# Softmax denominators by DMA instead of selector matmuls and transposes

### Which function is being tuned?

```python
q = (src @ Wq + bq).reshape(Bb, Nn, h, dh).transpose(0, 2, 1, 3)
k = (src @ Wk + bk).reshape(Bb, Nn, h, dh).transpose(0, 2, 1, 3)
scores = jnp.einsum('bhid,bhjd->bhij', q, k) / np.sqrt(dh)
attn = jax.nn.softmax(scores, axis=-1)
out = jnp.zeros_like(q)
for r in range(Wv.shape[0]):
    v_r = (src @ Wv[r] + bv[r]).reshape(Bb, Nn, h, dh).transpose(0, 2, 1, 3)
    mask = (adj_matrix == r)[:, None]
    out = out + jnp.einsum('bhij,bhjd->bhid', attn * mask, v_r)
attn_out = out.transpose(0, 2, 1, 3).reshape(Bb, Nn, Dm) @ Wo + bo
x = _ln(src + attn_out, g1, beta1)
ff = jax.nn.gelu(x @ W1 + b1, approximate=False) @ W2 + b2
return _ln(x + ff, g2, beta2)
```

### What was edited?

The denominators of U (partitions 16, 48, 80 and 112) go by one DMA into a tile DEN of 128x64, VectorE takes the reciprocals there, a second DMA writes them to a scratch tensor `rows` in DRAM, and four more read each of its rows back, repeated over 32 partitions, into RB (the space of PM's first buffer). VectorE multiplies U by RB. The gather stands at the start of SyncE's program for the next graph, ahead of that graph's first loads; the store and the four loads stand in tick 5, and SyncE waits for the store between them. The selector matmuls, the repeating copies and the transposes are gone; the number of steps stays.

```diff
-    post = [("sm",)] + [("rb", gi) for gi in range(4)] + [("wo", half) for half in range(2)] + ln(2) + ff(1) + ln(3)
+    post = [("wo", half) for half in range(2)] + ln(2) + ff(1) + ln(3)
...
-        RCP = sb("RCP", [P, 16, 4])
+        DEN = sb("DEN", [P, N // 16])
+        RB = PM[:, 0, :, :]
...
+            def denominators(b):
+
+                sp.wait_ge(*at("u_done", b, 2))
+                sp.dma_start(DEN[:, :], U[DH:P:32, :, :]).then_inc(sems["den_in"], 16)
+
             def post(b, in_loop):
+                if not in_loop:
+                    denominators(b)
+                sp.wait_ge(*at("den_rcp", b, 1))
+                sp.dma_start(rows.rearrange("x (q n) -> (x q) n", q=32), DEN[:, :]).then_inc(sems["row_in"], 16)
+                sp.wait_ge(*at("row_in", b, 16))
+                for x in range(4):
+                    sp.dma_start(RB[32 * x:32 * x + 32, :, :].rearrange("p g n -> p (g n)"),
+                                 rows[x:x + 1, :].to_broadcast([32, 2 * N])).then_inc(sems["rb_in"], 16)
                 yield from idle(HEAD + 2 * LN + FF)
...
             def main(b, has_post, has_pre, has_gat):
+                if has_post:
+                    denominators(graph_of(b, -1))
                 load_am(b, 0, not has_post)
...
             def post(b, in_loop):
-                yield from idle(2)
-
-                act.wait_ge(*bank_read(b, ("sm",)))
-                act.wait_ge(*at("u_done", b, 2))
-                FA = AREAS["post"][0]
-                for gi in range(4):
-                    nc.scalar.copy(FA[:, gi, :].rearrange("p (a k) -> p a k", k=32),
-                                   RCP[:, 4 * gi:4 * gi + 4, :].rearrange("p a (h o) -> p (a h) o", o=1)
-                                   .to_broadcast([P, 16, 32])).then_inc(sems["rx_ready"], 1)
-                    yield
-                yield from idle(HEAD - 6)
+                yield from idle(HEAD)
...
             def post(b, in_loop):
-                yield
-                key = ("sm",)
-                dve.wait_ge(*bank_full(b, key))
-                nc.vector.reciprocal(RCP[:, :, :].rearrange("p a h -> p (a h)"), bank(key)[:, 0:64]).then_inc(free(key), 1)
-                yield from idle(3)
+                dve.wait_ge(*at("den_in", b, 16))
+                nc.vector.reciprocal(DEN[:, :], DEN[:, :]).then_inc(sems["den_rcp"], 1)
+                yield from idle(4)
+                dve.wait_ge(*at("rb_in", b, 16 * 4))
                 for gi in range(4):
-                    key = ("rb", gi)
-                    dve.wait_ge(*bank_full(b, key))
-                    nc.vector.tensor_tensor(U[:, gi, :], U[:, gi, :], bank(key)[:, :], ALU.mult).then_inc(free(key), 1)
+                    nc.vector.tensor_tensor(U[:, gi, :], U[:, gi, :], RB[:, gi, :], ALU.mult).then_inc(sems["un_ready"], 1)
                     yield
...
-                pe.wait_ge(*at("u_done", b, 2))
-                key = ("sm",)
-                for a in range(16):
-                    ins = nc.tensor.matmul(bank(key)[:, 4 * a:4 * a + 4], U[:, a // 4, a % 4 * P:(a % 4 + 1) * P], SEL[:, :],
-                                           start=True, stop=True)
-                ins.then_inc(full(key), 1)
-                yield from idle(3)
-                for gi in range(4):
-                    key = ("rb", gi)
-                    pe.wait_ge(*at("rx_ready", b, gi + 1))
+                yield from idle(8)
+                pe.wait_ge(*at("un_ready", b, 4))
+                for half in range(2):
+                    key = ("wo", half)
                     if not first_use(key):
                         pe.wait_ge(*bank_idle(b, key))
-                    for c in range(4):
-                        ins = nc.tensor.transpose(bank(key)[:, c * P:(c + 1) * P], AREAS["post"][0][:, gi, c * P:(c + 1) * P], IDF[:, :])
-                    ins.then_inc(full(key), 1)
-                    yield
-                yield
-                for gi in range(4):
-                    pe.wait_ge(*bank_read(b, ("rb", gi)))
-                for half in range(2):
-                    key = ("wo", half)
-                    pe.wait_ge(*bank_idle(b, key))
                     for g in range(2):
                         ins = nc.tensor.matmul(bank(key)[:, :], WO[:, g, :], U[:, 2 * g + half, :], start=(g == 0), stop=(g == 1))
```

More of the change, by code:

```diff
@@ L79, in bank_plan, with build @@
     return plan, used
-def build(nc, xT, adjT, gwt, mats, wv, wo, cols, bv, outT):
+def build(nc, xT, adjT, gwt, mats, wv, wo, cols, bv, outT, rows):
     nc.disable_value_cache = True
@@ L115, in build @@
         MEAN = sb("MEAN", [P, P])
-        SEL = sb("SEL", [P, 4])
         IDF = sb("IDF", [P, P])
@@ L215, in build @@
             ("rcp_ready", 2 * NT), ("whs_ready", 2 * NT), ("e_used", 2 * (NT - 1)),
-            ("pre_rs", 2), ("post_rs", 2), ("pre_ln", 4), ("post_ln", 4), ("rx_ready", 4),
+            ("pre_rs", 2), ("post_rs", 2), ("pre_ln", 4), ("post_ln", 4),
+            ("den_in", 16), ("den_rcp", 1), ("row_in", 16), ("rb_in", 16 * 4), ("un_ready", 4),
             ("p1_ready", 2), ("r1_ready", 2), ("p2_ready", 2), ("p3_ready", 2),
@@ L470, in _ @@
             nc.gpsimd.memset(IDB[:, :], 0.0).then_inc(pmade, 1)
-            nc.gpsimd.memset(SEL[:, :], 0.0).then_inc(pmade, 1)
-            pool.wait_ge(pmade, 7)
+            pool.wait_ge(pmade, 6)
             nc.gpsimd.affine_select(out=CEN[:, :], in_=CEN[:, :], compare_op=ALU.not_equal, fill=1.0 - 1.0 / F,
@@ L479, in _ @@
                                     base=0, pattern=[[-1, P]], channel_multiplier=1).then_inc(pmade, 1)
-            nc.gpsimd.affine_select(out=SEL[:, :], in_=SEL[:, :], compare_op=ALU.not_equal, fill=1.0, base=-DH,
-                                    pattern=[[-32, 4]], channel_multiplier=1).then_inc(pmade, 1)
             def ln(b, i, part):
@@ L551, in _ @@
             for k, name in enumerate(("a1s", "a2s")):
-                act.wait_ge(pmade, 11)
+                act.wait_ge(pmade, 9)
                 nc.scalar.activation(AREP[:, k, :], ZERO, ACT.Identity, bias=col(name)).then_inc(made, 1)
@@ L1063, in _ @@
             pe.wait_ge(w_in, 16 * NW)
-            pe.wait_ge(pmade, 11)
+            pe.wait_ge(pmade, 9)
             pe.wait_ge(dmade, 15)
@@ L1435 @@
     args.append(nc.dram_tensor("out_T", (B, F, N), F32, kind="ExternalOutput").ap())
+    args.append(nc.dram_tensor("rows", (4, 2 * N), F32, kind="Internal").ap())
     build(nc, *args)
```

### Where does the old version spend its time?

The page is one execution under the profiler, slowest core; times in us unless marked ns, Lnnn a source line. Parts: engine busy times, 40 slices in busy tenths (PEclk is TensorE's granted clock), DMA queues, the critical chain, the costliest instruction groups (busy, mean ns, idle before and its releaser), DMA issues.

```text
span 2312.2 us, 28449 instructions
## 1 busy us (share of the span) xinstructions
PE 1978.8 (86%) x9176; PEld 779.3 (34%) x9176; DVE 1752.0 (76%) x2088; ACT 1110.2 (48%) x1521; POOL 413.7 (18%) x159
## 2 busy tenths in 40 slices
PE   3676888898988988988898888989898998988997
PEld 1333322253224432244232542225322442243233
DVE  6575987888876778867878788777887778778761
ACT  2343446543653445635455345544465454633552
POOL 0002700064001610035100550006400130012000
PEclk8788879997998979989799888999899997988887
DMA  3115302141022300232020420213102210231000
GB/s 117 37 46 98 112 1 37 31 107 47 1 37 66 100 21 1 37 92 84 10 37 5 107 74 1 37 43 96 46 2 37 47 46 10 37 55 46 1 1 9
DMA packets 37756, 105.29 MB, mean 46 GB/s; under 512 B 5904, under 2 KB 6288, under 8 KB 37456
## 3 DMA queue, kind: packets, MB, share of 16 engines
q1 hardware_dynamic: 37584, 103.12, 18.4%
HBM read 73.35 MB, written 4.19 MB: 34 GB/s over the span
## 4 chain that ended last, share of the span: by engine, by line
issue 54%; PE 19%; POOL 11%; DVE 7%; DMA 6%; ACT 2%; POOLq 0%; DVEq 0%; SPq 0%; ACTq 0%
POOL NM L522 7%; PE pv L1301 6%; DMA AN<-in_adjT 6%; PE st L1293 4%; POOL M L515 3%; DVE MX L1005 3%; PE ms L1229 2%; PE st L1264 1%; DVE PM L1030 1%; DVE LP L879 1%; DVE LP L888 1%; PE ms L1165 1%; POOL PT L489 1%; PE ms L1209 1%; PE ms L1116 1%
## 5 line engine op out<-in xcount | busy, mean ns | idle before, releaser
L1030 DVE TENSOR_TENSOR PM<-PT,M 128x1024 f32<-128x1024 f32 x512 | 602.9, 1221 | 209.3 <-ACT PT L746 208.1
L1005 DVE TENSOR_REDUCE MX<-st 128x1 f32<-128x1024 f32 x512 | 609.0, 1219 | 159.8 <-PE st L1264 157.9
L746 ACT ACTIVATE PT<-st 128x1024 f32<-128x1024 f32 x512 | 496.2, 1020 | 292.1 <-PE st L1293 292.1
L1264 PE MATMUL st<-KS,QS 96*128 96x512 bf16 x1024 | 359.7, 455 | 127.7 <-DVE MX L1005 51.6
L489 POOL TENSOR_TENSOR PT<-PT,POW 128x8 f32<-128x8 f32 x32 | 59.0, 1844 | 1683.4 <-DVE PT L803 1683.4
L1293 PE MATMUL st<-QS,KS 99*128 99x512 bf16 x1024 | 298.2, 415 | 27.8 <-issue 20.0
L1301 PE MATMUL pv<-PM,VV 128*32 128x512 f32 x2048 | 276.0, 612 | 45.7 <-DVE PM L1030 45.7
L1229 PE MATMUL ms<-LP,WHS 128*128 128x512 f32 x512 | 251.9, 618 | 60.4 <-DVE WHS L898 59.1
L1301 PE MATMUL pv<-PT,VV 128*32 128x512 f32 x2048 | 278.5, 616 | 0.0
L654 ACT ACTIVATE LP<-LP,LMIN 128x1024 f32<-128x1024 f32 x128 | 147.0, 1149 | 181.9 <-DVE LMIN L888 181.9
L1264 PEld LDWEIGHTS st<-KS,QS 96*128 96x128 bf16 x1024 | 93.2, 108 | 374.0 <-DVE MX L1005 190.3
(11 more groups left out here) (146 smaller groups left out, 1806.9 us busy)
## 6 DMA issues: line engine op xcount, KB each, us to landing
AN<-in_adjT SPq DMA_DIRECT2D x64, 512.0 KB, 3.5
AM<-in_adjT SPq DMA_DIRECT2D x64, 512.0 KB, 3.4
QS<-QP SPq DMA_DIRECT2D x96, 128.0 KB, 5.3
KS<-QP SPq DMA_DIRECT2D x96, 128.0 KB, 5.5
XT<-in_xT SPq DMA_DIRECT2D x8, 512.0 KB, 3.6
out_T<-PM SPq DMA_DIRECT2D x8, 512.0 KB, 2.6
MAT<-in_mats SPq DMA_DIRECT2D x1, 1280.0 KB, 5.5
QS<-CR SPq DMA_DIRECT2D x48, 8.0 KB
```

Source lines behind the costliest of these rows:

```text
L746: nc.scalar.activation(PT[:, n % 3, 2 * pr:2 * pr + 2, :], st[pr][:, :, :], ACT.Exp).then_inc(sems["p_ready"], 1)
L1005: nc.vector.reduce_max(MX[:, g, t, h:h + 1], st[tick % 2][:, :, :].rearrange("p a n -> p (a n)"), AX.X).then_inc(sems["mx_read"], 1)
L1030: nc.vector.tensor_tensor(PM[:, n % 2, 2 * pr:2 * pr + 2, :], PT[:, n % 3, 2 * pr:2 * pr + 2, :], M1[:, t:t + 1, hs(it)].to_broadcast([P, ...
L1264: ins = nc.tensor.matmul(st[tick % 2][:, half, :], QS[0:KROWS, h, t * P:(t + 1) * P], KS[0:KROWS, h, hs(half)], start=True, stop=True)
```

### How long did it take before?

| | before |
|---|---|
| time, median of 3 runs | 2308.93 us (2307.37 to 2314.61) |
| profiled execution: its span | 2312.2 us |
| PE busy | 1978.8 us (86%) |
| DVE busy | 1752.0 us (76%) |
| ACT busy | 1110.2 us (48%) |
| POOL busy | 413.7 us (18%) |
| 512 KB adjacency load, issue to landing (median) | AN 3.5 us, AM 3.4 us |
| DMA | 105.29 MB, mean 46 GB/s |

### What happened to the run time?

The kernel now needs 1.1% more time.

The changed kernel takes 2337.36 us (median of 4 runs, 2333.08 to 2339.98) against 2309.32 us before: the ratio is 1.0111, with a 95% interval of 1.0091 to 1.013. It is slower by 1.1%, 28 us.

The account below looks back on a forecast made before the run. TensorE was taken as the bound in the next graph's first maxima ticks. About 4 us net per graph, 28 us for seven, less 3 us lost in the tail: 2309 - 28 + 3 = 2284 us, range 2255 to 2322.

Parts of the forecast that it names:

- The gain: First ticks of the next graph's maxima stage: removed selector matmuls (4.85 us) and transposes (2.4 us) save up to 7.2 us per graph.
- The price: Same ticks, seven graphs: the added transfers cost 2 us of VectorE stall and 1 us of later adjacency tile issue.
- The size of the broadcast: After the reciprocal: the 1 MB broadcast takes 5 us, estimated from the page's 3.5 us for a 512 KB load.
- The tail: After the last graph: new chain up to the output projection takes 13.4 us against 13.2 us; 3 us lost in all.
- The other 3 us: In the tail: idle TensorE may run its next matmuls at the lower clock, 3 us lost.
- The way to the other side: Maxima stages: broadcast queues behind input loads, tiles behind it; VectorE and ScalarE stall 10 us per graph; about 2333 us; slower 0.22.

### Why was the prediction wrong?

The main cause of the 28 us: the change puts a 1 MB broadcast on the DMA engines just when the next adjacency tile is due. The broadcast takes 6.75 us, for which VectorE waits, and it stretches the tile's load from 3.4 to 5.8 us, for which ScalarE and through it TensorE's feed-forward wait. The five row maxima there (ticks 9 to 14 of the next graph's maxima stage) go from 8.0 to 15.2 us. With the broadcast cut to 32 KB and everything else left, the kernel took 2310.26 us in place of 2337.36 us, no longer than before the change. With no transfer at all it took 2274.36 us. So the chain of transfers costs 63 us in all, 27 us by the bytes of the broadcast and 36 us by its steps and waits. The change lost because that is more than the removal won.

- **The gain, a step that failed.** The prediction valued the removed TensorE work at its full duration, 7.2 us per graph, because TensorE was busy 14.84 of 15.00 us and 17.80 of 18.00 us there. With the transfers left out altogether, the stages became 3.4 us shorter each. The selector matmuls (4.85 us) gave 3.5 us in ticks 0 to 9, and the rest of their time fits a wait that they had filled: without them TensorE waits 1.2 us for GpSimd's step of the layer norm. The transposes (2.4 us) gave nothing: ticks 9 to 14 took 8.6 us without them and 8.0 us with them; in one graph both took 8.1 us, the one without at a mean granted clock of 0.79, the other at 1.00. VectorE was busy throughout in both (8.00 of 8.00 us), so it was the bound in these ticks, which a window of 18 us had hidden (15.05 us busy). A busy engine showed that work would fit, not that taking it out would save its time.
- **The price, the step that failed most.** It was put at 2 us of VectorE stall and 1 us because SyncE issues the next tile later. Measured against the kernel without transfers it is 51.6 us over the seven stages (817.3 against 765.7), 7.4 us per graph where 3 us were forecast. VectorE's wait was 3.5 us in the graph looked at and 5.4 us on the mean of the seven. The tile was issued 2.2 us after GpSimd had freed its buffer (1310.76 against 1308.52 us), 1 us was charged; the store, for which SyncE was to be blocked, had landed by then, and the 2.2 us went into issuing the four broadcasts (1.92 us); what the prediction left out is that the tile then also loads more slowly, by 2.4 us, and that ScalarE's wait for it stops a second chain. With VectorE's wait taken away and all transfers kept, ticks 9 to 14 still took 13.9 us. In the last graph, where that second chain has no work, the same edit brought them from 15.6 to 8.1 us. So either wait alone costs most of the whole (VectorE's by that one graph), and mending one wins little: 10.3 us over the seven stages, 4.6 us of them in the last graph. The lower clock of TensorE in these ticks is not the main cause: in a graph where its mean was 0.64, the kernel without transfers took 8.9 us for them.
- **The size of the broadcast.** 5 us were estimated from the 512 KB load's 3.5 us; it took 6.75 us in the tail, with nothing else in flight. It goes to 32 partitions in each transfer, where the tile's load goes to 128. The Trainium skill's page "SBUF — State Buffer", section "Door 1: The DMA port swizzle (why [64,N] ≈ [32,N])", says that partitions 0 to 31 reach half of the ports, and gives 189 GB/s for 1 MiB against 328 GB/s over 128 partitions. 1 MB in 6.75 us is 155 GB/s; the four transfers here go to the four quarters of the partitions and overlap, which is not the case that the page measures, and no run here loads the same bytes over 128 partitions, so that this is the reason is not shown.
- **The tail.** The new chain was to take 13.4 us up to the output projection, and it took 13.7 us; that sum held, in part by luck, as the store took 1.5 us in place of 2.5 and the broadcast 6.75 us in place of 5. The other 3 us, for a lower clock after the idle time, did not come: the output projection took 5.10 us, 5.46 us before, and the tail grew by 0.5 us (66.1 to 66.6 us).
- **The way to the other side** that the prediction named (broadcast and tiles behind one another, VectorE and ScalarE both stalled, 2333 us) is the nearest to what happened: both engines stalled. That its time came within 4 us is partly luck: it set a stall of 10 us per graph against a saving of 7.2 us, and 7.4 us and 3.4 us were measured. Nor is it the order in the queue that counts (below). Its first half, the delayed loads ahead of the broadcast, was seen in the first of the seven stages, where the store took 9.4 us behind the transfers of the score stacks.

In the loop of the changed kernel the gather was never waited for: VectorE's wait for it appears once, in the tail, with 5.9 us from its last work.

The queue is not the cause: with store and broadcast issued by ScalarE, the tile went out without delay and took 8.3 us, and the kernel 2341.39 us. Nor did another place help: with the chain ahead of the first tick and the stacks' transfers moved behind it to tick 21, ticks 9 to 14 took 8.4 us with the full broadcast, but the stacks then delayed a later tile (7.5 us), VectorE waited for the gather ahead of the first tick, and the kernel took 2340.03 us. No order of the transfers that keeps the gain of 3.4 us per graph was found; whether there is one stays open, and a second buffer for the adjacency tile was not tried.

### What carries over to other kernels?

When on-chip work is traded for a transfer, look at what else the DMA engines carry in that stretch and who waits for it: in the graph looked at, a 512 KB tile that loads in 3.4 us alone took 5.8 us behind a 1 MB transfer in the same queue and 8.3 us beside one from another. Here the tile has a single buffer and its reader also drives another chain, and so the delay became a stall, though no instruction of the change touches that tile. And price the removal of work on a busy engine by what the neighbours allow, in windows no longer than the stretch that the work fills: here 7.2 us of matmuls and transposes were worth 3.4 us.

### What was not expected of the hardware?

Two transfers from two queues did not end one after the other: the tile and the broadcast, issued 0.8 us apart by SyncE and ScalarE, both ended late, at 1314.93 and 1315.89 us, 8.3 and 10.1 us after issue. And where TensorE waits in the changed kernel, its granted clock is often at the lower of its two levels, 1.2 GHz: in ticks 9 to 14 of one graph the mean was 0.63 of full speed after the change (10.17 us busy of 13.60) and 1.00 before (7.74 of 8.00). The window of the kernel after:

```profile
1310.60:1324.20 13.60, 10.17 (x17) 3.67 (x18) 8.72 (x10) 2.50 (x4) 9.08 (x4) 0.63 0.60 168
```
